# Self-attention: the ones product of a long unit two scores behind its weighing

### Which function is being tuned?

```python
h = _ln(x, ln1_g, ln1_b)
q, k, v = jnp.split(_lin(h, attn_qkv_w, attn_qkv_b), 3, axis=-1)
scores = jnp.einsum('bhqd,bhkd->bhqk', q, k) * scale
scores = jnp.where(mask, scores, -jnp.inf)
w = jax.nn.softmax(scores, axis=-1)
out = jnp.einsum('bhqk,bhkd->bhqd', w, v)
```

### What was edited?

The ones product of a unit whose exponentials GpSimd does not add up, and that is all 512 columns wide ("long"), leaves its place directly behind the unit's weighing. It is issued after the fourth score and the items behind it, before the next unit's first score. All other units keep the order. The signal that a unit is done (`unit_done`) still goes with its last product. `sum_unit` is the second half of the old `weigh`.

```diff
@@ def weigh(g):
                 last = pe.matmul(out[part, start:CH], v[u][:, k, part], pt[:, g % PT, h, start:CH],
                                  start=first, stop=final)
+            if not is_long(g):
+                sum_unit(g, last)
+
+        def is_long(g):
+            w, q, k = UNITS[g]
+            return k not in summed_of(q) and start_of(q, k) == 0
+
+        def sum_unit(g, last=None):
+            w, q, k = UNITS[g]
+            n, start, final = chunk_of(w, q), start_of(q, k), g == last_unit[w, q]
             if k not in summed_of(q):
                 opens = (w, q) not in opened
                 opened.add((w, q))
@@
                 if h == 1 and g >= 2:
                     weigh(g - 2)
+                if h == 3 and g >= 2 and is_long(g - 2):
+                    sum_unit(g - 2)
         for g in range(len(UNITS) - 2, len(UNITS)):
             weigh(g)
+            if is_long(g):
+                sum_unit(g)
```

### What does the profiler show before the change?

One profiled execution on the slowest core, in us unless ns is written; L12 is line 12 of the kernel. 1 busy time (PEld: TensorE's weight loads), 2 busy tenths in 40 slices (PEclk: granted clock), 3 DMA queues, 4 the chain that ended last, 5 costly groups with the idle time before them and its releaser, 6 DMA issues.

```text
span 3584.5 us, 56393 instructions
## 1 busy us (share of the span) xinstructions
PE 3518.7 (98%) x21224; PEld 2605.3 (73%) x21224; DVE 1875.5 (52%) x3904; ACT 1451.2 (40%) x2688; POOL 1229.9 (34%) x950
## 2 busy tenths in 40 slices
PE   8999999999999999999999999999999999999998
PEld 7997888888888854544544545548888888888887
DVE  6885333333332267666666666657777743333332
ACT  5886111111222225555555555555565641111111
POOL 3677100000221124545545445465555450000000
PEclk9999999999999979999999999999999999999999
DMA  3444111111245562313313313222222241010110
GB/s 121 131 143 145 54 50 48 49 49 50 82 150 188 186 166 66 92 42 82 89 41 86 85 42 90 63 69 63 72 83 83 69 135 36 36 35 35 36 46 12
DMA packets 227365, 286.68 MB, mean 80 GB/s; under 512 B 26390, under 2 KB 110102, under 8 KB 227120
## 3 DMA queue, kind: packets, MB, share of 16 engines
q1 hardware_dynamic: 224768, 280.50, 26.0%
q10 hardware_dynamic: 2352, 2.88, 0.3%
HBM read 173.49 MB, written 109.31 MB: 79 GB/s over the span
## 4 chain that ended last, share of the span: by engine, by line
PE 50%; issue 5%; POOL 5%; DVE 3%; ACT 1%; DVEq 0%; POOLq 0%; ACTq 0%
PE b_banks L1184 9%; PE b_banks L1202 8%; PE b_banks L1172 7%; PE b_banks L80 7%; PE b_banks L82 7%; PE b_banks L81 7%; PE b_banks L1211 4%; POOL b_e L1660 1%; DVE b_sa_part_max L1078 1%; POOL b_x_lo L1633 1%; POOL b_res L1642 1%; PE b_banks L1218 1%; POOL b_y L1656 1%; ACT b_sa_pt L1125 0%; DVE b_sa_scrap L1081 0%
## 5 line engine op out<-in xcount | busy, mean ns | idle before, releaser
L1125 ACT ACTIVATE b_sa_pt<-b_banks 128x512 f32<-128x512 f32 (+3 forms) x1280 | 607.6, 536 | 476.1 <-PE b_banks L1184 470.3
L1078 DVE TENSOR_REDUCE b_sa_part_max<-b_banks 128x1 f32<-128x512 f32 x768 | 482.5, 683 | 155.6 <-PE b_banks L1172 154.9
L1184 PE MATMUL b_banks<-early_sa_q,early_sa_k 97*128 97x512 f32 (+3 forms) x1280 | 491.0, 402 | 6.0 <-ACT b_sa_pt L1125 5.6
L1172 PE MATMUL b_banks<-early_sa_k,early_sa_q 96*128 96x512 f32 (+3 forms) x1280 | 475.9, 391 | 12.5 <-DVE b_sa_ones L1064 4.7
L1184 PEld LDWEIGHTS b_banks<-early_sa_q,early_sa_k 97*128 97x128 f32 x1280 | 238.8, 190 | 294.6 <-ACT b_sa_pt L1125 152.0
L1081 DVE CUSTOM_DVE_ANT_0 b_sa_scrap<-b_banks,b_sa_mask_row 128x128 bf16<-128x128 f32 (+3 forms) x512 | 235.2, 486 | 174.0 <-PE b_banks L1172 169.3
L1172 PEld LDWEIGHTS b_banks<-early_sa_k,early_sa_q 96*128 96x128 f32 x1280 | 247.6, 194 | 104.2 <-DVE b_sa_part_max L1078 48.9
L343 ACT ACTIVATE b_ff_act_out<-b_banks,cols 128x512 f32<-128x512 f32 x128 | 88.4, 690 | 567.6 <-PE b_banks L82 567.6
L343 ACT ACTIVATE a_ff_act_out<-a_banks,cols 128x512 f32<-128x512 f32 x128 | 88.3, 690 | 550.8 <-PE a_banks L82 550.7
L349 DVE CAST b_ff_h_hi<-b_ff_act_out 128x512 fp32r<-128x512 f32 x128 | 77.3, 604 | 446.9 <-ACT b_ff_act_out L343 446.9
L1035 POOL TENSOR_TENSOR b_sa_acc<-b_sa_acc,b_sa_pt 128x1024 f32<-128x1024 f32 x128 | 304.2, 2400 | 19.7 <-ACT b_sa_pt L1125 18.9
(11 more groups left out here) (242 smaller groups left out, 7726.4 us busy)
## 6 DMA issues: line engine op xcount, KB each, us to landing
early_sa_k<-qk SPq DMA_DIRECT2D x96, 256.0 KB, 4.2
early_sa_q<-qk SPq DMA_DIRECT2D x93, 256.0 KB, 4.6
a_ff_raw<-norm_t SPq DMA_DIRECT2D x64, 256.0 KB, 5.2
qk<-a_ff_w_hi SPq DMA_DIRECT2D x12, 1024.0 KB, 4.2
qk<-a_ff_w_lo SPq DMA_DIRECT2D x12, 1024.0 KB, 6.5
a_x_raw<-in_x_t SPq DMA_DIRECT2D x32, 256.0 KB, 3.7
a_res<-in_x SPq DMA_DIRECT2D x32, 256.0 KB, 3.8
y_a<-a_normed SPq DMA_DIRECT2D x32, 256.0 KB, 2.1
```

Source lines behind the costliest of these rows:

```text
L1078: dve.tensor_reduce(found, mp[:, i % MP, 0:width], AX_X, ALU.max).then_inc(item_read, 1)
L1125: act.activation(pt[:, g % PT, h, start:CH], sc[:, (g * HG + h) % SC, start:CH], ACT.Exp, scale=SCALE).then_inc(exp_done, 1)
L1172: pe.matmul(mp[:, i % MP, 0:width], qs[n % QR][0:STACK, h, t * P:t * P + P], ks[u][block_][0:STACK, h, 0:width], start=True, stop=True).th ...
L1184: pe.matmul(sc[:, (g * HG + h) % SC, start:CH], ks[u][k // TT][0:STACK + 1, h, k % TT * P:k % TT * P + P], qs[n % QR][0:STACK + 1, h, star ...
```

### How fast was the old version?

| what | value |
|---|---|
| median of 3 runs | 3587.91 us (3585.88 to 3590.07) |
| profiled execution, time and span | 3586.25 and 3584.5 us |
| granted TensorE clock, mean | 0.994 |
| busy over the span: PE, DVE, ACT, POOL | 3518.7, 1875.5, 1451.2, 1229.9 us |
| busy in 1940 to 2140 us: PE, DVE, ACT, POOL | 198.04, 130.28, 117.31, 100.47 us of 200, clock 1.00 |
| idle of PE before scores (L1184) | 6.0 us in all |
| idle of PE before items (L1172) | 12.5 us in all |

### What happened to the run time?

New time over old: 1.0046, so close to no change.

| | before | after |
|---|---|---|
| median | 3587.91 us (3585.88 to 3590.07, 5 runs) | 3604.71 us (3604.01 to 3605.74, 5 runs) |
| ratio | 1 | 1.0046, 95% interval 1.0036 to 1.0057 |
| span of the profiled execution | 3584.5 us | 3604.0 us |
| granted TensorE clock, mean | 0.994 | 0.993 |

The account below looks back on a forecast made before the run. TensorE bounds the second layer's self-attention stage, busy 198.04 of 200 us. About 32 us of added borders, less 5 to 10 us of shrunken waits, gave net about +25 us on 3587.9: 3613 us, range 3598 to 3624.

Parts of the forecast that it names:

- what comes back from waits: In second layer self-attention, the 1.85 us pause cut in two shrinks VectorE and ScalarE waits; 5 to 10 us back.
- more borders between full-array and small-tile products: Second layer self-attention: each long unit pays run borders twice, not once: 112 x 0.29 = 32 us on TensorE's path.
- The eight ones products that open a bank: In second layer self-attention, these stand later and may miss their wait for the drained sums; no size given.
- The other side of the forecast, 3570 us: Small-tile borders mostly read-bank waits another order hides: second border free, marked idle nearly gone, about 3570 us; chance faster 0.11.

### Why was the prediction right, and where a term was off?

The forecast was slower, 3613 us with a range of 3598 to 3624. The time is 3604.71 us. The direction and the mechanism hold. One term of the sum, what comes back from waits, was mis-sized by more than half, and the other was 5 us too small. The two errors pull in opposite directions on the time, 13 us too long and 5 us too short, so a part of the sum's closeness is luck.

- **The main cause: more borders between full-array and small-tile products.** The forecast was that each ones product cut off from its weighing pays a second time for the change to small tiles and back. It does. A run is a stretch of small-tile products without a score or item between; the change gives 110 ones products a run of their own: 429 runs instead of 319 between the first weighing and the last small-tile product. Each run costs TensorE 0.336 us at its borders, which adds 36.9 us. With the ones product moved even further, by four scores instead of two, but put directly ahead of the next weighing, so that no border is added, the kernel took 3590.41 us against 3588.21 (ratio 1.0004, interval 0.9994 to 1.0013). The border, not the delay, is what costs. The prediction had 0.29 us for 112 units, 32 us; it left out the 0.02 us by which the first block of a run is longer, and read the distance ahead of a run as 0.08 us longer where the median is 0.095. The Trainium skill says in "TensorEngine Tiling (Array Packing)", section Key Properties, that changing the tiling mode drains TensorE. The traces fit that: among scores and items the weights are loaded 0.23 us ahead of their product, within a small-tile run the ones product's first weights 0.43 us ahead, and at each change they are loaded only when the new product starts. The kernel's scores and items also take another type of operand (float32r) than its weighings and ones products (float32), and no run separated that from the shape of the tiles.

- **The mis-sized term: "I estimate that 5 to 10 us come back".** 20.9 us came back: 10.3 us of waits ahead of scores, 8.4 ahead of the items, 2.3 ahead of small-tile runs. 1.2 us of it is the clock, whose lower level reached 4.0 us into the stage before and 1.4 us after. The estimate started from the idle time that the profile marks before scores and items, 6.0 and 12.5 us in the whole kernel. By the distances between starts the waits of this stage alone were 83.4 us before the change, 1.9 us of lower clock among them. Most are shorter than the tail of the product ahead, which still counts as busy, so they are not marked. Breaking one pause of 1.85 us in two let ScalarE and VectorE keep up with three banks each. That the place of the break matters was tried: with the ones product only one score behind its weighing the borders were the same and 10.7 us came back, for 3616.75 us. That part of the gain is VectorE's was tried too. With the row maxima read out of 128 columns instead of up to 512, in both orders, only 9.7 us came back, and the change cost 25.8 us (3563.59 against 3537.83). ScalarE's share was not tried by itself. The distances point to it: ahead of a score that stands directly behind another score, and whose bank ScalarE has to read first, the waits fell from 16.9 to 10.4 us, and with short row maxima from 16.8 to 10.3.

- **The eight ones products that open a bank.** The forecast let them miss their wait for ScalarE's copy of the finished sums, for an unstated gain. In the trace before, seven weight loads are marked as waiting 3.6 us in all for that copy, and after the change that mark is gone. It was worth nothing: with the clock at its full level, no ones product there starts more than 0.02 us later behind its weighing than an undisturbed one.

- **The other side of the forecast, 3570 us.** It needed the second border to be free and the idle time to vanish. The borders are paid in full, whatever stands beside them: before, after and with VectorE's work cut the median distance from a small-tile run's last 512-column block (the eight records of one weighing or ones product) to the next product is 0.97 us (with another block ahead) or 1.00 us (alone), and the next one 0.34 us.

The net of the two terms, 36.9 - 20.9 = 16.0 us, is what the stage grew by in the two profiled executions; the medians say 16.8 us.

### What carries over to other kernels?

Where full-array and small-tile products alternate, count the changes between the two and multiply by the price of one, read from the distances of starts; keep small-tile work of different kinds together, even if some of it is then several scores late. A long pause for the other engines can be worth breaking, but only if what comes back is more than the border: here 21 us for 37. When TensorE looks busy for 98%, sum up the distances between its starts against undisturbed ones before judging what waits are worth: here the marked idle before scores and items was 12.9 us in the stage, and the waits ahead of them 62.8. Check the clock first in every stretch that is summed up: a product at the lower level looks like a wait.

### What did the runs show of the hardware that was not expected?

- Reading 128 instead of up to 512 columns for the row maxima took 50.4 us off the kernel, though VectorE was only 65% busy in that stretch (130.28 of 200 us). Most of it went in waits that no idle column lists, not only ahead of items: also ahead of scores (6.6 us) and at small-tile runs (10.6 us), which do not themselves wait for VectorE. Of those two, what shrank stood directly behind items: ahead of runs it fell there from 9.6 us to nothing, ahead of scores from 8.9 to 3.2. Directly behind scores it stayed, 4.2 and 4.1 us ahead of runs, 16.9 and 16.8 ahead of scores. So a part of what an item waits for shows in the distance behind it and not ahead. Why was not tried.
- The weight loader's idle time must not be read as loss. Its idle before the scores' weights, put down to ScalarE, grew from 152.0 us to 279.5 us (1320 to 2400 us) with the change, while the waits ahead of scores by the distances fell by 10.3 us. At a border the loader stands still until the run is over, and the profile names an exponential. Before the score at 2056.36 us of the changed kernel it marks 0.84 us of idle so, while the exponential that this score needs was over at 2053.80, before the run had begun (2055.36).
- A border costs the same with a single score between two runs as with many products: that score takes 0.42 us to the next start instead of 0.24, which is its share of both.
